# Modulation rows with the weight matrix as moving operand, a start stage that loads in parts, and constant attention rows taken from DRAM

### What does this kernel compute?

```python
# L0: both norms are scaled and shifted by a vector made of the condition c
ss = silu(c) @ W_ss + b_ss                     # W_ss 256x512, twice (q side and kv side)
scale, bias = split(ss, 2)
xq = (1 + scale) * norm(x) + bias
# L2 and L3: six vectors each
mod = silu(c) @ W_mod + b_mod                  # W_mod 256x1536
shift_a, scale_a, gate_a, shift_m, scale_m, gate_m = split(mod, 6)
# each of the five attentions
attn = softmax(q @ k.T * 16 ** -0.5); out = attn @ v
```

### What was edited?

In all three modulations the matrix becomes the moving operand: a stationary operand of one column gives rows of 512, which DVE and ACT copy to SBUF, and small products of one row against a one turn them into columns; the gate vectors are made between the two. The modulation of L0 becomes part of the start stage. That stage loads x in two parts and the context in four, with the modulation's weights between them, and the mask's columns last. It also writes three constant rows to a scratch tensor in DRAM, and the mask row three times. The attention stages fetch the constant rows of `q` and `k` by six DMAs of SP, where DVE and POOL filled them with memsets; PE does the product for the bound after one lead piece, where it came after two, and the spread after three, where it came after four.

```diff
+def mod_pe(nc, g, pe, s, b, w, ncol, gates=(), brow=None):
+    n, each = ncol * P // BANK, BANK // P
+    for k in range(KC):
+        for i in range(n):
+            mm = nc.tensor.matmul(b.rows[32 * i:32 * i + 1, :], g.silu[:, k:k + 1], w[:, k, i * BANK:(i + 1) * BANK], start=(k == 0), stop=(k == KC - 1))
+    mm.then_inc(s.rows_ready, 1)
+    for i, c in enumerate(gates):
+        for k in range(KC):
+            nc.tensor.matmul(b.gate[:, i, 0:D], g.silu_b[:, k, :], w[:, k, c * P:c * P + D], start=(k == 0), stop=False)
+        nc.tensor.matmul(b.gate[:, i, 0:D], g.ones[0:1, :], brow[0:1, i, :], start=False, stop=True).then_inc(s.gates_ready, 1)
+    for i in range(n):
+        if i % 2:
+            pe.wait_ge(s.rows_act, i // 2 + 1)
+        else:
+            pe.wait_ge(s.rows_dve, i // 2 + 1)
+        for c in range(each):
+            mm = nc.tensor.matmul(b.cols[:, i, c:c + 1], b.line[32 * i:32 * i + 1, c * P:(c + 1) * P], g.ones[32 * i:32 * i + 1, 0:1], start=True, stop=True)
+    mm.then_inc(s.cols_ready, 1)
+def mod_act(nc, act, s, b, ncol):
+    act.wait_ge(s.rows_ready, 1)
+    for i in range(1, ncol * P // BANK, 2):
+        nc.scalar.activation(b.line[32 * i:32 * i + 1, :], b.rows[32 * i:32 * i + 1, :], ACT.Copy).then_inc(s.rows_act, 1)
+def mod_dve(nc, g, dve, s, b, bcol, ncol, mod0, scales, gates=(), gate0=0):
+    n, each = ncol * P // BANK, BANK // P
+    dve.wait_ge(s.rows_ready, 1)
+    for i in range(0, n, 2):
+        nc.vector.tensor_copy(b.line[32 * i:32 * i + 1, :], b.rows[32 * i:32 * i + 1, :]).then_inc(s.rows_dve, 1)
+    if gates:
+        dve.wait_ge(s.gates_ready, len(gates))
+        nc.vector.tensor_copy(g.gate[:, gate0:gate0 + len(gates), :], b.gate[:, :, 0:D]).then_inc(s.mod_done, 1)
+    dve.wait_ge(s.cols_ready, 1)
+    done = 2 if gates else 1
+    nc.vector.tensor_tensor(g.mod[:, mod0:mod0 + ncol].rearrange("p (i c) -> p i c", c=each), b.cols[:, :, 0:each],
+                            bcol[:, :].rearrange("p (i c) -> p i c", c=each), ALU.add).then_inc(s.mod_done, 1)
+    dve.wait_ge(s.mod_done, done)
+    for c in scales:
+        v = g.mod[:, mod0 + c:mod0 + c + KC]
+        nc.vector.tensor_scalar(v, v, 1.0, None, ALU.add).then_inc(s.mod_done, 1)
...
+            for i in range(2):
+                sp.dma_start(g.x[:, 8 * i:8 * (i + 1), :], a.x[0, 8 * i * P:8 * (i + 1) * P].rearrange("(t p) d -> p t d", p=P)).then_inc(x_in[i], 16)
+            start_loads(nc, sp, group)
+            for i, (t0, t1) in enumerate(part):
+                sp.dma_start(g.ctx[:, t0:t1, :], a.ctx_1024[0, t0 * P:t1 * P].rearrange("(t p) d -> p t d", p=P)).then_inc(ctx_in[i], 16)
+            sp.dma_start(g.ctx[0:rest, full, :], a.ctx_1024[0, full * P:CTX]).then_inc(ctx_in[3], 16)
+            sp.dma_start(b.mrow[:, :], a.mask_BxS2_bf0).then_inc(s.mask_in, 16)
...
+            sp.dma_start(g.mask_row, b.mrowh[:, :, :]).then_inc(s.mask_out, 16)
+            sp.wait_ge(s.const, 6)
+            sp.dma_start(g.const_rows[0:2], b.crow[0:2, :, :]).then_inc(s.mask_out, 16)
+            sp.dma_start(g.const_rows[2:3], b.crow[32:33, :, :]).then_inc(s.mask_out, 16)
+            sp.wait_ge(s.mask_out, 48)
...
+            pool.wait_ge(s.const, 4)
+            nc.gpsimd.memset(b.crow[0:32, :, :].bitcast(F32), TWO_BIG).then_inc(s.const, 1)
+            pool.wait_ge(s.const, 5)
+            nc.gpsimd.memset(b.crow[32:33, :, :].bitcast(F32), 0.0).then_inc(s.const, 1)
+        @block.tensor
+        def _(pe):
+            pe.wait_ge(s.silu_done, 1)
+            pe.wait_ge(s.const, 1)
+            loaded(pe, group)
+            mod_pe(nc, g, pe, s, b, w, 8)
...
+            loaded(dve, group)
+            mod_dve(nc, g, dve, s, b, bcol, 8, 0, [0, 4])
             finish_statistics_dve(nc, g, dve, s, 1e-5)
...
+            nc.vector.tensor_scalar(b.mrowh[:, :, :], b.mrow[:, :].unsqueeze(1).broadcast_to([1, HEADS, CTX]), MASKED, None, ALU.mult).then_inc(s.mask_done, 1)
...
-            sp.wait_ge(s.q_rows, 2)
-            sp.wait_ge(s.k_rows, 4)
-            if mask_row is not None:
-                for o in (0, TILE2):
-                    for r in range(HB):
-                        sp.dma_start(b.k[o + MASKROW:o + MASKROW + 1, r, 0:n], mask_row).then_inc(s.mask_in, 16)
+            for o in (0, TILE2):
+                sp.dma_start(b.q[o + MASKROW:o + MASKROW + 1, :, :], g.const_rows[0:1, :, 0:QROWS]).then_inc(s.rows_in, 16)
+                sp.dma_start(b.k[o + MROWS:o + ROWS, :, :], g.const_rows[0:2, :, 0:NT * P]).then_inc(s.rows_in, 16)
+                if mask_row is None:
+                    sp.dma_start(b.k[o + MASKROW:o + MASKROW + 1, :, :], g.const_rows[2:3, :, 0:NT * P]).then_inc(s.rows_in, 16)
+                else:
+                    sp.dma_start(b.k[o + MASKROW:o + MASKROW + 1, :, 0:n], g.mask_row).then_inc(s.rows_in, 16)
...
-            for o in (32, 96):
-                nc.gpsimd.memset(b.k[o:o + 32, :, :].bitcast(F32), TWO_BIG).then_inc(s.k_rows, 1)
-            pool.wait_ge(s.k_rows, 2)
-            for i, o in enumerate((32, 96)):
-                nc.gpsimd.memset(b.k[o:o + 1, :, :].bitcast(F32), 0.0).then_inc(s.k_rows, 1)
-                pool.wait_ge(s.k_rows, 3 + i)
...
-            for at in range(2):
-                lead_piece(at)
+            lead_piece(0)
             pe.wait_ge(s.wabs, 1)
             pe.wait_ge(s.xmax, 2)
             for j in range(2):
                 for k in range(KC):
                     mm = nc.tensor.matmul(b.acc[0:1, j * D:(j + 1) * D], b.xmax[:, j, k:k + 1], wabs[:, j, k, :], start=(k == 0), stop=(k == KC - 1))
             mm.then_inc(s.bounds, 1)
+            lead_piece(1)
             lead_piece(2)
-            lead_piece(3)
             pe.wait_ge(s.step, 7)
             nc.tensor.matmul(b.acc[:, 0:3], g.ones[0:1, :], b.v8[0:1, 4:7], start=True, stop=True).then_inc(s.spread, 1)
-            for at in range(4, FIRST):
+            for at in range(3, FIRST):
                 lead_piece(at)
-            if mask_row is not None:
-                pe.wait_ge(s.mask_in, 32 * HB)
+            pe.wait_ge(s.rows_in, 6 * 16)
...
-            for o in (32, 96):
-                nc.vector.memset(b.q[o:o + 32, :, :].bitcast(F32), TWO_BIG).then_inc(s.q_rows, 1)
...
-        scratch = [("mask_row", [1, CTX])]
+        scratch = [("mask_row", [1, HEADS, CTX]), ("const_rows", [3, HEADS, TOK])]
...
-            start(nc, g, a, [m_in])
-
-            modulation(nc, g, "m0", w, bcol, m_in, 8, 0, [0, 4])
+            start(nc, g, a, w, bcol, m_in)
```

More of the change, by code:

```diff
@@ L148, with mod_tiles @@
 STAT_SEMS = ["stats", "aggr", "eps_added", "std", "rstd"]
-def start(nc, g, a, also):
+MOD_SEMS = ["rows_ready", "rows_dve", "rows_act", "cols_ready", "gates_ready", "mod_done"]
+def mod_tiles(ncol, gates):
+    n = ncol * P // BANK
+    return ([("line", [P, BANK], F32)], [("rows", [P, BANK], F32), ("cols", [P, n, BANK], F32), ("gate", [P, max(1, gates), BANK], F32)])
+def mod_pe(nc, g, pe, s, b, w, ncol, gates=(), brow=None):
[16 more added lines that the diff above has]
+    mm.then_inc(s.cols_ready, 1)
@@ L155, in start @@
+def start(nc, g, a, w, bcol, group):
     full = CTX // P
     rest = CTX - full * P
-    with stage(nc, "start", ["cond_in", "x_in", "ctx_in", "mask_set", "mask_in", "small_in", "const", "silu_done", "bcast",
-                             "done", "ctx_stats", "ctx_aggr", "mask_done", "mask_out"] + STAT_SEMS,
-               [("cst", [P, CT, 6], F32), ("mcol", [P, CT], mybir.dt.uint8), ("mrow", [1, CTX], mybir.dt.uint8), ("mrowh", [1, CTX], F16)]) as (s, b, block):
+    part = [(0, 4), (4, 8), (8, full)]
+    sb, ps = mod_tiles(8, 0)
+    with stage(nc, "start", ["cond_in", "x_in0", "x_in1", "ctx_in0", "ctx_in1", "ctx_in2", "ctx_in3", "mask_set", "mask_in", "small_in", "const", "silu_done", "bcast",
+                             "done", "ctx_stats", "ctx_aggr", "mask_done", "mask_out"] + STAT_SEMS + MOD_SEMS,
+               [("cst", [P, CT, 6], F32), ("mcol", [P, CT], mybir.dt.uint8), ("mrow", [1, CTX], mybir.dt.uint8), ("mrowh", [1, HEADS, CTX], F16), ("crow", [33, HEADS, TOK], F16)] + sb, ps) as (s, b, block):
+        x_in, ctx_in = [s.x_in0, s.x_in1], [s.ctx_in0, s.ctx_in1, s.ctx_in2, s.ctx_in3]
@@ L163, in _ @@
                 sp.dma_start(g.cond[:, :], a.cond_1024.rearrange("o (k p) -> p (o k)", p=P)).then_inc(s.cond_in, 16)
-            sp.dma_start(g.x[:, :, :], a.x[0].rearrange("(t p) d -> p t d", p=P)).then_inc(s.x_in, 16)
+            for i in range(2):
[5 more added lines that the diff above has]
+            sp.dma_start(b.mrow[:, :], a.mask_BxS2_bf0).then_inc(s.mask_in, 16)
             sp.wait_ge(s.mask_set, 1)
@@ L170, in _ @@
                 sp.dma_start(g.affine[:, 1], as_columns(a.L1_xcond_ln_beta)).then_inc(s.small_in, 16)
[L171 to L175, removed]
-            sp.wait_ge(s.mask_done, 2)
-            sp.dma_start(g.mask_row, b.mrowh[:, :]).then_inc(s.mask_out, 16)
-            sp.wait_ge(s.mask_out, 16)
+            sp.wait_ge(s.mask_done, 2)
```

(32 more changed lines are left out.)

### Where does the old version spend its time?

How to read it: one execution, slowest core, us unless ns; L and a number is a source line. 1 busy time by engine, 2 the same in 40 slices (tenths; PEclk the granted TensorE clock), 3 DMA queues, 4 the chain that set the end, 5 groups by cost and what they waited for, 6 DMA issues and landing times. The chain is left out here.

```text
span 4306.3 us, 84555 instructions
## 1 busy us (share of the span) xinstructions
PE 4053.8 (94%) x32618; PEld 1633.7 (38%) x32618; DVE 3174.7 (74%) x4240; ACT 3054.5 (71%) x5269; POOL 269.1 (6%) x695
## 2 busy tenths in 40 slices
PE   6899998999997999998899998979999997999999
PEld 3233336545563232324333334632232333333346
DVE  6899974431036999996699996159999966999960
ACT  2899991211113999997499996129999973999961
POOL 1100000000002000000200000020000003000000
PEclk9999998999998999999899999989999998999999
DMA  2000000010001000000000001010000001000000
GB/s 69 12 20 17 16 21 26 0 49 10 1 0 28 17 14 18 18 13 9 19 20 17 16 16 37 0 28 13 18 18 17 14 1 26 16 21 16 16 22 20
DMA packets 87678, 78.62 MB, mean 18 GB/s; under 512 B 42516, under 2 KB 75749, under 8 KB 87276
## 3 DMA queue, kind: packets, MB, share of 16 engines
q1 hardware_dynamic: 86316, 72.12, 7.2%
q10 hardware_dynamic: 960, 1.10, 0.2%
HBM read 27.30 MB, written 2.10 MB: 7 GB/s over the span
## 5 line engine op out<-in xcount | busy, mean ns | idle before, releaser
L844 DVE TENSOR_REDUCE L3sat_mx<-L3sat_ring 128x2 f32<-128x1024 f32 x512 | 589.7, 1218 | 44.9 <-PE L3sat_ring L635 40.3
L844 DVE TENSOR_REDUCE L2sat_mx<-L2sat_ring 128x2 f32<-128x1024 f32 x512 | 589.7, 1218 | 44.8 <-PE L2sat_ring L635 40.2
L743 ACT ACTIVATE L3sat_p<-L3sat_s,L3sat_alpha 128x512 f32<-128x512 f32 x1024 | 611.4, 709 | 14.9 <-PE L3sat_s L657 9.7
L743 ACT ACTIVATE L2sat_p<-L2sat_s,L2sat_alpha 128x512 f32<-128x512 f32 x1024 | 611.4, 709 | 14.9 <-PE L2sat_s L657 9.7
L844 DVE TENSOR_REDUCE L3cat_mx<-L3cat_ring 128x2 f32<-128x802 f32 x512 | 477.2, 987 | 47.8 <-PE L3cat_ring L635 41.8
L844 DVE TENSOR_REDUCE L2cat_mx<-L2cat_ring 128x2 f32<-128x802 f32 x512 | 477.2, 987 | 46.9 <-PE L2cat_ring L635 40.9
L844 DVE TENSOR_REDUCE L0at_mx<-L0at_ring 128x2 f32<-128x802 f32 x512 | 477.2, 987 | 46.8 <-PE L0at_ring L635 40.6
L743 ACT ACTIVATE L3cat_p<-L3cat_s,L3cat_alpha 128x512 f32<-128x512 f32 (+1 forms) x832 | 496.2, 697 | 9.9 <-PE L3cat_s L657 9.3
L743 ACT ACTIVATE L2cat_p<-L2cat_s,L2cat_alpha 128x512 f32<-128x512 f32 (+1 forms) x832 | 496.2, 697 | 9.8 <-PE L2cat_s L657 9.2
L743 ACT ACTIVATE L0at_p<-L0at_s,L0at_alpha 128x512 f32<-128x512 f32 (+1 forms) x832 | 496.0, 696 | 9.1 <-PE L0at_s L657 8.5
L668 PE MATMUL L3sat_acc<-L3sat_p,L3sat_v 128*32 128x256 f32 x4096 | 328.0, 392 | 12.6 <-ACT L3sat_o_t L735 10.9
(11 more groups left out here) (524 smaller groups left out, 5062.5 us busy)
## 6 DMA issues: line engine op xcount, KB each, us to landing
L2sat_k<-L2s_part SPq DMA_DIRECT2D x93, 64.0 KB, 2.3
L3sat_k<-L3s_part SPq DMA_DIRECT2D x93, 64.0 KB, 2.3
L0at_k<-L_part SPq DMA_DIRECT2D x93, 50.0 KB, 2.2
L2cat_k<-L2c_part SPq DMA_DIRECT2D x93, 50.0 KB, 2.2
L3cat_k<-L3c_part SPq DMA_DIRECT2D x93, 50.0 KB, 2.2
L_w<-in_L_xcond_e_w SPq DMA_DIRECT2D x3, 1536.0 KB, 12.7
L0at_q<-L_part SPq DMA_DIRECT2D x189, 16.0 KB, 1.8
L2sat_q<-L2s_part SPq DMA_DIRECT2D x189, 16.0 KB, 1.8
```

The source lines that it names most:

```text
L743: nc.scalar.activation(b.p[0:rows, tile_at % PB, u, :], b.s[0:rows, unit % 3, :], ACT.Exp, scale=b.alpha[0:rows, 2:3]).then_inc(s.probs, 1)
L844: nc.vector.tensor_reduce(b.mx[:, gr.job % 2, gr.at:gr.at + gr.count], b.ring[:, gr.bank:gr.bank + gr.count, 0:WIDE], AX.X, ALU.max).then_ ...
```

### How long did it take before?

| what | value |
|---|---|
| time, median of 3 runs | 4298.64 us (4294.79 to 4299.1) |
| the profiled execution: its own time, its span | 4308.06 us, 4306.3 us |
| granted PE clock, mean, as a share of full speed | 0.972 |
| PE busy | 4053.8 us (94%) |
| DVE busy | 3174.7 us (74%) |
| ACT busy | 3054.5 us (71%) |
| POOL busy | 269.1 us (6%) |
| PE, first slice of the 40 of the span | 6 tenths (8 or 9 in most others) |
| DVE memset of q's rows, two in each attention | 1.34 us each |
| POOL memset of k's rows, four in each self attention | 10.7 us together |

### Did it help?

The edit saved 0.82% of the run time.

With the change the kernel takes 4262.89 us (median of 4 runs, 4257.35 to 4267.93); the kernel before took 4298.47 us on the same chip. The ratio is 0.9918, 95% interval 0.9902 to 0.9934: 35.6 us faster, with an interval of 28 to 42 us. The profiled execution has a span of 4266.1 us, 40.2 us less than that of before. PE is busy for 4027.2 us (94%), DVE 3159.6, ACT 3057.3 and POOL 226.1 us; the mean granted clock is 0.978.

What follows compares the result with a forecast made beforehand. Most of the time was taken as PE-bound and untouched, with gains where PE waits: leads 17, start 4, modulations 4, sum 25 us, so 4298.6 - 25 = 4273.6 us; predicted 4273 us, 4262 to 4287 in 8 of 10 cases.

Steps and rivals of the forecast that it cites:

- 17 us in the leads of the five attentions: Attention leads: the spread comes about 4.5 us earlier in each self attention, 3, 3 and 2 us in the cross attentions.
- 4 us in the start stage: Start stage: m0's products and one stage boundary leave the path, the mask row costs some 4 us more; net 4 us.
- 4 us in the two later modulations: Modulations m2 and m3: rows, gates and short passes take 12.5 us plus a short DVE tail, 2 us less each.
- 12 passes of 0.43 us: Modulations m2 and m3: PE's rows of 512 cost 12 passes at 0.43 us, the pace of the lead pieces.
- 24 short passes of 0.18 us: Modulations m2 and m3: after gates of about 3 us, PE does 24 short passes at 0.18 us each.
- three times as long: Start stage: the mask row comes last, is three times as long and has a DRAM write behind it, some 4 us more.
- That stays: Start stage: the context's statistics still begin at 21.52 us, because 4.7 MB must land first.

### Why was the prediction right, and where its sum was not?

The forecast was 25 us faster, from 17 us in the leads of the five attentions (what each of them does before its heads run), 4 us in the start stage and 4 us in the two later modulations. The kernel became 35.6 us faster (4298.47 to 4262.89 us, ratio 0.9918, interval 0.9902 to 0.9934), at the fast edge of the stated range. That it stayed inside owes something to luck: 10.9 us too little for the modulations stood against 4.8 too much for the start, and some 9 us of the 40.2 by which the two spans differ lie in stretches for which nothing was forecast.

**Main cause.** Two gains of similar size, and they add up: in the traces the spread, on which the scaling of q and k waits, comes 16.9 us earlier over the five attentions, because POOL no longer fills rows of k beside DVE's small steps, and the modulations of L2 and L3 (stages m2 and m3) are 14.9 us shorter, because three rows of products run side by side and the clock falls less. With the attention leads alone as before (both fills of constant rows and PE's order) the kernel took 4286.85 us, ratio 0.9972: 23 us of the gain are given back. With the modulations' products alone in the old form it took 4281.00 us, ratio 0.9954: 15.5 us. The two together are 38.7 us, against 35.6 measured, and each ratio is known to about 7 us.

**The leads: right, and by the step named.** The argument was that the spread of three numbers, on which all scaling of q and k waits, was held by DVE's memsets and by POOL's fill of k, which stretched a DVE step on two numbers to 2.68 us, and that it would come 4.5 us earlier in a self attention and 2 to 3 us in a cross attention. In the trace it comes 4.6 us earlier in each self attention, and 3.0, 2.5 and 2.2 us in the cross attentions: 16.9 us, forecast 17. POOL's share is shown by putting POOL's fill of k back alone: 4282.25 us (ratio 0.9957), 16.8 us lost (11.2 in the spans of the two traces), the spreads at 9.86 to 11.69 us after the stage's begin in the first four attentions, where they were at 7.35, and single DVE instructions on two numbers lasting 2.67 and 2.49 us, until a memset of POOL ended. Up to the first product of q and k the five leads then took 126.1 us, where they took 125.0 before and 107.4 after, so POOL's fill alone is enough to lose the whole of it. DVE's own memsets of q were never put back alone. In L3's cross attention POOL's fill moved the spread by 0.05 us alone, and PE's old order brought it 2.0 us earlier, so the 2.2 us there are left to DVE's memsets; that is an argument by elimination. The Trainium skill's page "SBUF — State Buffer", under "Who interferes with whom", states that a DVE instruction in a two-port mode and a GpSimd instruction exclude each other for a whole instruction; by that rule a small step lasts until the memset beside it ends, and these traces agree, with 2.67 us for an instruction that takes 0.16 us without POOL's fill (that the step ran in such a mode the traces do not show). PE's order added little to this: with it alone put back the spreads moved by 2.4 us in all.

**The modulations: mechanism right, size wrong.** The step that failed is the term "12 passes of 0.43 us", 5.2 us for the rows, and with it "24 short passes of 0.18 us", a price read where the granted clock was 0.61. In m3, the later of the two, the rows took 1.89 us and the short passes 1.89 us, and m2 and m3 became 6.8 and 8.1 us shorter, 14.9 together, where 4 were forecast. I had taken the pace of the passes from products whose output fills all 128 partitions, without seeing that the three rows lie on partitions 0, 32 and 64. With all rows on partition 0 the same twelve passes took 5.31 us in m3, close to the 5.2 of the forecast, and the whole modulation 12.63 us, where it was 8.37; the 24 short passes took 2.73 us. That kernel took 4280.59 us (ratio 0.9950), 13.8 us more, of which the traces show 7.6. The Trainium skill's page "TensorEngine Tiling (Array Packing)", under "Tiling Modes", counts four independent tiles of 128x32, which work at the same time; by that rule three rows in three tiles cost at best what one costs, and the trace agrees with 5.31 / 1.89 = 2.8 times. The clock's share was also missed on the good side: with the matrix stationary and one moving column the granted clock of m3 was 0.58 (0.60 with the old form put back alone, over 15 us); with rows of 512 it was 1.00 in this trace, so the gates behind them ran at full speed. That 1.00 is partly luck: in three other kernels with the same m3 the clock was 0.89, 0.86 and 0.75 over it, and it took 8.90, 9.14 and 10.41 us. It stays well under the 16.48 us of before in all of them; in m2 the clock was 0.54 with the old form and 0.71 to 0.73 with the new.

**The start: the gain did not come.** The forecast netted 4 us: the separate modulation of 7 us and a stage boundary taken off the path, 8 us in all, against 4 us for the mask row and its write. The stage instead became 0.8 us longer (34.95 to 35.73 us). The term that failed is the mask row: "three times as long" was 5.14 us where the single row had 0.97, and with the wait for the write behind it 8.5 us lie between its start and L0's first norm instruction, which eats the whole of the 8. With the row made once and written three times it took 0.98 us, and the next stage began at 31.84 us; the kernel took 4259.11 us (ratio 0.9908), not told from 4262.89 by the times. "That stays", said of the context's statistics at 21.52 us, was not right either: they now wait for the modulation's columns and not for data, and began at 22.13 us. In two other kernels with this start stage the short products took 1.52 us where they took 2.74, the statistics began at 20.13 and 20.70 us and the stage ended at 33.74 and 34.31. So the sign of the 0.8 us is not shown, only that the forecast 4 us are missing or mostly missing.

**What was not forecast.** From the first product of q and k to the first product with v the five attentions took 254.4 us after and 263.4 before, and the stretch behind that, to the last product with v, took 2798.6 us and 2793.8; the two together are 4.2 us shorter. Of the 9.0 us, 7.2 lie in the two self attentions. In the kernel before, PE waited 2.74 and 2.83 us there for the first q, and the granted clock over the next 10 us was 0.52 (two products in 0.61 us); after, it waited 0.98 and 1.07 us, and the clock was 1.00 (0.39 us). The shorter wait comes with PE's new order: with the old order alone put back it is 2.68 and 2.79 us again. In all 16 self attentions traced, waits of 2.7 to 2.8 us went with a lower clock in four of five cases (54.2 to 57.1 us to the first product with v, and 52.7 in the fifth), waits up to 1.24 us in none of eleven (52.7 to 54.4 us). In all four kernels with the new lead the two self attentions took 105.3 to 108.7 us, where they took 114.2 before. So some 5 to 9 us of this stretch come with the change (an estimate from these two figures), but the lead is not shown to be the whole cause: with PE's old order alone put back they took 106.9 us, and with all of the old lead 110.1. Part is paid back at once: over the 10 us behind the first product with v the granted clock was 0.71 before, as a mean of the five attentions, and 0.60 after, and the later stretch is longer. That holds for the kernel after and all six made from it (0.58 to 0.63, and 2796 to 2799 us), also for those with the old leads or the old modulations. So neither of the two gains explains it, and its cause stays open, as does why the clock stayed up in the fifth case.

### What carries over to other kernels?

A memset on an engine that is off the path can still hold the engine that is on it: look for instructions on two numbers that last microseconds, and fetch constants by DMA, or fill them at another time. Products whose output has one row should put their rows on partitions 0, 32 and 64, so that they run side by side. Work taken off the path is worth nothing until what now ends the stage is shorter too: cost the new last instruction by its own shape, with the wait for its write, and look which of its engine's other work stands in front of it.

### What did the runs show of the hardware?

- A product of float32 with one stationary column and 512 moving ones took 0.44 us on average in each of its two passes when all outputs lay on partition 0 (5.31 us for 12), and 0.157 us when they lay on partitions 0, 32 and 64 (1.89 us for 12), both at a granted clock of 1.00. Short products of one row against a one gained as well: 2.73 us for 24 with all rows on partition 0, 1.89 us with rows on 0, 32 and 64.
- Beside a memset of POOL, DVE's TENSOR_SCALAR steps on two numbers lasted until the memset ended (2.67 and 2.49 us, 0.16 without it); a reciprocal and a SCALAR_TENSOR_TENSOR between them took their usual 0.15 and 0.13 us.
- Filling 1 partition took POOL as long as filling 32: two memsets of 1x3072 and two of 32x3072 took 5.36 us each pair.
- DVE's conversion of one byte row with a factor took 0.98 us for 1601 elements (0.61 ns each) and 5.14 us for the same row repeated to 4803 (1.07 ns each): repeating it in the operand made each element 1.75 times as dear.
- The granted clock fell in the old form of m3 (0.58, with PE busy for 14.86 of 16.48 us). In the new form it was 1.00 in the trace shown (PE busy for 6.99 of 8.37 us), and 0.75 to 0.89 in three other kernels with the same stage; in m2 it was 0.54 and 0.72.
- Behind a wait of 2.68 to 2.83 us of PE the granted clock over the next 10 us was 0.52, 0.52, 0.66, 0.83 and 1.00; behind waits of 0.54 to 1.24 us it was 1.00 in eleven of eleven cases.
